# The first feed-forward stage of an eight-stage network, rewritten as a software pipeline over three token tiles

## The edit

`ternary_ffn` takes the place of `quantised_ffn` for this stage; the weights and the arithmetic on each tile stay. VectorE now normalises all eight tiles and quantises four of them ahead of its work on the weights; the row maxima and scales of the first quantisation come four tiles at a time. The other four tiles are quantised in the first four passes of the loop. TensorE has two first products out before the loop; in pass b it does the first product of tile b + 2 and then the second product of tile b - 1. ScalarE does, in pass b, Gelu of b, the copy of the first transpose of b + 2 and the copy of the second transpose of b - 1. VectorE does, in pass b, the second quantisation of b and the end of b - 2. h has three buffers, the scales have one column per tile, the waits that free buffers are written out, the loops are unrolled, and the block is opened with `no_gpsimd_drain=True`. Removed lines are mostly left out, since the functions stand above.

```diff
-def quantised_ffn(nc, g, a, name, w, rms_norm):
...
+def ternary_ffn(nc, g, a, name, w):
...
+        HALF = B // 2
+        z, t1 = st.sb("z", [P, B, D]), st.sb("t1", [P, D])
+        q1, q1T = st.sb("q1", [P, HALF, D], BF16), st.sb("q1T", [P, 2, DC, P], BF16)
+        max1, lim1, inv1, out1 = (st.sb(n, [P, B]) for n in ("max1", "lim1", "inv1", "out1"))
+        h, shifted = st.sb("h", [P, 3, FF]), st.sb("shifted", [P, FF])
+        q2, q2T = st.sb("q2", [P, 2, FF], BF16), st.sb("q2T", [P, 2, FC, P], BF16)
+        max2, lim2, inv2, out2 = (st.sb(n, [P, B]) for n in ("max2", "lim2", "inv2", "out2"))
...
+        w_act, w_pe, w_pool, w_dve, wq_ready, unit, w_mean = ternary_weights(nc, st, g, w, wq, False)
+        with nc.Block(no_gpsimd_drain=True) as block:
...
-                def first_product(b, k):
+                def turn_first(b):
                     pe.wait_ge(q1_ready, b + 1)
+                    if b >= 1:
+                        pe.wait_ge(q1T_ready, b)
                     for c in range(DC):
-                        mm = nc.tensor.transpose(ps_t1[:, c * P:(c + 1) * P], q1[:, k, c * P:(c + 1) * P], g.ident16[:, :])
+                        mm = nc.tensor.transpose(ps_t1[:, c * P:(c + 1) * P], q1[:, b % HALF, c * P:(c + 1) * P],
+                                                 g.ident16[:, :])
                     mm.then_inc(q1_turned, 1)
+                def first_product(b):
+                    k = b % 2
                     pe.wait_ge(q1T_ready, b + 1)
+                    if b >= 2:
+                        pe.wait_ge(gelu_ready, b - 1)
                     for n in range(2):
                         for c in range(DC):
                             mm = nc.tensor.matmul(ps_h[:, k, n * 512:(n + 1) * 512], q1T[:, k, c, :],
                                                   w1q[:, c, n * 512:(n + 1) * 512], start=(c == 0), stop=(c == DC - 1))
                     mm.then_inc(h_ready, 1)
...
+                def turn_second(b):
+                    k = b % 2
                     pe.wait_ge(q2_ready, b + 1)
+                    if b >= 1:
+                        pe.wait_ge(q2T_ready, b)
                     for c in range(FC):
                         mm = nc.tensor.transpose(ps_t2[:, c * P:(c + 1) * P], q2[:, k, c * P:(c + 1) * P], g.ident16[:, :])
                     mm.then_inc(q2_turned, 1)
+                def second_product(b):
+                    k = b % 2
                     pe.wait_ge(q2T_ready, b + 1)
+                    if b >= 2:
+                        pe.wait_ge(x_done, b - 1)
                     for c in range(FC):
                         mm = nc.tensor.matmul(ps_y[:, k, 0:D], q2T[:, k, c, :], w2q[:, c, :],
                                               start=(c == 0), stop=(c == FC - 1))
                     mm.then_inc(y_ready, 1)
+                turn_first(0)
                 pe.wait_ge(wq_ready, 1)
-                first_product(0, 0)
-                steps(pe, step)
+                first_product(0)
+                turn_first(1)
+                first_product(1)
+                for b in range(B + 1):
+                    if b + 2 < B:
+                        turn_first(b + 2)
+                        first_product(b + 2)
+                    if b >= 1:
+                        turn_second(b - 1)
+                        second_product(b - 1)
             @block.scalar
             def _(act):
                 w_act(act)
...
+                def turn_in(b):
                     act.wait_ge(q1_turned, b + 1)
...
+                    if b >= 2:
+                        act.wait_ge(h_ready, b - 1)
+                    nc.scalar.copy(q1T[:, b % 2, :, :].rearrange("p c t -> p (c t)"), ps_t1[:, 0:D]
+                                   ).then_inc(q1T_ready, 1)
+                def gelu(b):
+                    act.wait_ge(h_ready, b + 1)
+                    act.wait_ge(factors, 1 if b < HALF else 2)
+                    if b >= 3:
+                        act.wait_ge(shifted_ready, b - 2)
+                    nc.scalar.activation(h[:, b % 3, :], ps_h[:, b % 2, :], ACT.Gelu, scale=out1[:, b:b + 1]
+                                         ).then_inc(gelu_ready, 1)
+                def turn_out(b):
                     act.wait_ge(q2_turned, b + 1)
...
+                    if b >= 2:
+                        act.wait_ge(y_ready, b - 1)
+                    nc.scalar.copy(q2T[:, b % 2, :, :].rearrange("p c t -> p (c t)"), ps_t2[:, :]).then_inc(q2T_ready, 1)
+                turn_in(0)
+                turn_in(1)
+                for b in range(B + 1):
+                    if b < B:
+                        gelu(b)
+                    if b + 2 < B:
+                        turn_in(b + 2)
+                    if b >= 1:
+                        turn_out(b - 1)
             @block.vector
             def _(dve):
                 means_of_all(nc, g, means_ready)
...
+                dve.wait_ge(rstd_ready, 2)
+                for b in range(B):
+                    nc.vector.tensor_scalar(z[:, b, :], g.X[:, b, :], g.mv[:, b, 0:1], g.rstd[:, b:b + 1],
+                                            ALU.subtract, ALU.mult).then_inc(z_ready, 1)
+                chain_a = Chain(dve, sem_a, 3)
+                def scales_one(n):
+                    s = slice(n * HALF, (n + 1) * HALF)
+                    dve.wait_ge(z_ready, (n + 1) * HALF)
+                    chain_a.start(n)
+                    chain_a.link(nc.vector.tensor_reduce(max1[:, s], z[:, s, :], AX.X, ALU.max, apply_absolute_value=True))
+                    chain_a.link(nc.vector.tensor_scalar(lim1[:, s], max1[:, s], 1e-5, None, ALU.max))
+                    chain_a.link(nc.vector.reciprocal(inv1[:, s], lim1[:, s]))
+                    chain_a.end()
+                def quantise_one(b):
+                    k = b % HALF
+                    if b >= HALF:
+                        dve.wait_ge(q1_turned, b - HALF + 1)
+                    nc.vector.tensor_scalar(z[:, b, :], z[:, b, :], 127.0, inv1[:, b:b + 1], ALU.mult, ALU.mult
+                                            ).then_inc(scale1_ready, 1)
+                    dve.wait_ge(scale1_ready, b + 1)
+                    nc.vector.tensor_scalar(q1[:, k, :], z[:, b, :], MAGIC, MAGIC, ALU.add, ALU.subtract).then_inc(q1_ready, 1)
+                scales_one(0)
+                for b in range(HALF):
+                    quantise_one(b)
                 w_dve(dve, ps_y[:, 0, 0:2])
...
+                nc.vector.tensor_scalar(out1[:, 0:HALF], lim1[:, 0:HALF], unit[:, 0:1], None, ALU.mult
+                                        ).then_inc(factors, 1)
+                scales_one(1)
+                nc.vector.tensor_scalar(out1[:, HALF:B], lim1[:, HALF:B], unit[:, 0:1], None, ALU.mult
+                                        ).then_inc(factors, 1)
+                def scale_two(b):
+                    one = slice(b, b + 1)
                     dve.wait_ge(gelu_ready, b + 1)
...
+                    nc.vector.tensor_reduce(max2[:, one], h[:, b % 3, :], AX.X, ALU.max, apply_absolute_value=True
+                                            ).then_inc(max2_ready, 1)
+                    dve.wait_ge(max2_ready, b + 1)
+                    nc.vector.tensor_scalar(lim2[:, one], max2[:, one], 1e-5, None, ALU.max).then_inc(lim2_ready, 1)
+                    dve.wait_ge(lim2_ready, b + 1)
+                    nc.vector.reciprocal(inv2[:, one], lim2[:, one]).then_inc(scale2_ready, 1)
+                    nc.vector.tensor_scalar(out2[:, one], lim2[:, one], unit[:, 1:2], None, ALU.mult
+                                            ).then_inc(out2_ready, 1)
+                    dve.wait_ge(scale2_ready, b + 1)
+                def round_two(b):
+                    nc.vector.tensor_scalar(shifted[:, :], h[:, b % 3, :], 127.0, inv2[:, b:b + 1], ALU.mult, ALU.mult
+                                            ).then_inc(shifted_ready, 1)
+                    if b >= 2:
+                        dve.wait_ge(q2_turned, b - 1)
+                    dve.wait_ge(shifted_ready, b + 1)
+                    nc.vector.tensor_scalar(q2[:, b % 2, :], shifted[:, :], MAGIC, MAGIC, ALU.add, ALU.subtract
+                                            ).then_inc(q2_ready, 1)
+                def finish(b):
+                    dve.wait_ge(out2_ready, b + 1)
                     dve.wait_ge(y_ready, b + 1)
-                    nc.vector.scalar_tensor_tensor(g.X[:, b, :], ps_y[:, k, 0:D], small[:, k, 11:12], g.X[:, b, :],
+                    nc.vector.scalar_tensor_tensor(g.X[:, b, :], ps_y[:, b % 2, 0:D], out2[:, b:b + 1], g.X[:, b, :],
                                                    ALU.mult, ALU.add).then_inc(x_done, 1)
...
+                def count(b):
+                    dve.wait_ge(x_done, b + 1)
                     stats_of(nc, g, b).then_inc(stats_done, 1)
...
+                for b in range(B + 2):
+                    if b < B:
+                        scale_two(b)
+                        round_two(b)
```

(120 more changed lines are left out.)

## The computation

```python
def _L0_ffn_ref(x, w1, w2):
    EPS = 1e-05
    def _bitlinear(x, w):
        rms = jax.lax.rsqrt(jnp.maximum(jnp.mean(w * w), EPS))
        w_quant = jnp.clip(jnp.round(w * rms), -1.0, 1.0) / rms
        scale = 127.0 / jnp.maximum(jnp.max(jnp.abs(x), axis=-1, keepdims=True), EPS)
        x_quant = jnp.clip(jnp.round(x * scale), -128.0, 127.0) / scale
        return jnp.einsum('bsd,fd->bsf', x_quant, w_quant)
    h = _bitlinear(x, w1)
    h = jax.nn.gelu(h, approximate=False)
    return _bitlinear(h, w2)
...
x = x + _L0_xattn_ref(_layernorm(x, axis=-1), ...)
x = x + _L0_ffn_ref(_layernorm(x, axis=-1), L0_ffn_w1, L0_ffn_w2)
x = x + _L1_xattn_ref(_layernorm(x, axis=-1), ...)
...
```

## Baseline

| what | value |
|---|---|
| time, median of three runs | 1148.18 us |
| the profiled execution: its own time, and its span | 1150.65 us, 1148.9 us |
| stage `ffn0`, from the first layer-norm aggregate to the last statistics | 80.84 to 149.69 us |
| of that, ternary weights on VectorE | 86.97 to 94.49 us |
| of that, the token loop | 94.52 to 149.69 us |
| granted TensorE clock, 96.8 to 109.9 us | 0.51 |
| granted TensorE clock, 109.9 to 122.7 us | 1.00 |
| granted TensorE clock, 122.7 to 129.2, 129.2 to 135.3, 135.3 to 141.4 us | 0.74, 1.00, 0.64 |
| granted TensorE clock, 141.4 to 149.7 us | 0.50 |

### One profiled run, no edit

The page is one execution under the profiler, slowest core; times in us unless marked ns, Lnnn a source line. Parts: engine busy times, 40 slices in busy tenths (PEclk is TensorE's granted clock), DMA queues, the critical chain, the costliest instruction groups (busy, mean ns, idle before and its releaser), DMA issues. The chain is left out here.

```text
span 1148.9 us, 12755 instructions
## 1 busy us (share of the span) xinstructions
PE 779.4 (68%) x4267; PEld 514.7 (45%) x4268; DVE 545.6 (47%) x1152; ACT 311.6 (27%) x516; POOL 348.7 (30%) x327
## 2 busy tenths in 40 slices
PE   4964586999998454798799899995397620387000
PEld 2421244766775233687656455553254310276000
DVE  4878943556556686689251111115435650022332
ACT  2012433444445343355222122221164300011000
POOL 3940005523404453434116200004100057300771
PEclk9975888999998756599579999997689765599555
DMA  9800000000000000000095111112000511295364
GB/s 330 294 16 1 0 0 1 1 1 0 0 1 1 0 1 1 18 2 1 6 389 198 30 46 37 46 33 68 19 2 12 168 61 38 49 282 171 94 96 66
DMA packets 55457, 74.07 MB, mean 64 GB/s; under 512 B 7356, under 2 KB 46343, under 8 KB 55410
## 3 DMA queue, kind: packets, MB, share of 16 engines
q1 hardware_dynamic: 44722, 55.59, 14.7%
q0 software_dynamic: 6144, 13.54, 5.4%
q10 hardware_dynamic: 4544, 4.33, 1.2%
HBM read 54.80 MB, written 21.89 MB: 67 GB/s over the span
## 5 line engine op out<-in xcount | busy, mean ns | idle before, releaser
L2279 PE MATMUL moe_ps_gu<-arena,moe_rowsT 128*128 x184 | 86.7, 615 | 5.8 <-issue 5.0
L1216 PE MATMUL att_ps_s<-att_kbd,att_q_slot 128*128 128x512 f32 x128 | 72.2, 647 | 13.5 <-POOL att_kbd L1116 9.0
L2500 POOL DMA_INDIRECT moe_gate_up<-moe_y_slots,moe_slot x48 | 46.4, 967 | 88.0 <-DMA moe_y_slots<-moe_y 73.7
L2380 DVE TENSOR_TENSOR moe_h<-moe_silu,moe_ps_gu 128x512 f32<-128x512 f32 x23 | 15.8, 688 | 115.3 <-ACT moe_silu L2346 115.3
L1426 DVE TENSOR_REDUCE att_top<-att_ps_s 128x4 f32<-128x512 f32 x64 | 43.9, 686 | 41.1 <-PE att_ps_s L1220 40.2
L2491 POOL DMA_INDIRECT moe_z_slots<-moe_Z,moe_slot x48 | 46.9, 976 | 52.6 <-DVE moe_slot L1982 38.2
L1238 PEld LDWEIGHTS att_ps_o<-att_v,att_pt 128*128 128x128 f32 x512 | 62.2, 192 | 0.9
L2203 POOL DMA_INDIRECT moe_Z<-moe_y_slots,moe_slot x16 | 15.3, 956 | 154.8 <-DMA moe_y_slots<-moe_y 149.2
L1238 PE MATMUL att_ps_o<-att_v,att_pt 128*128 (+1 forms) x512 | 62.0, 249 | 0.0
L120 POOL TENSOR_SCALAR var<-mv 128x8 f32<-128x8 f32 x8 | 2.0, 246 | 196.7 <-DVE mv L128 196.7
L1116 POOL TENSOR_TENSOR att_kbd<-att_k_slot,L_head_mask 128x2048 f32<-128x2048 f32 x16 | 57.4, 3609 | 0.6
(11 more groups left out here) (390 smaller groups left out, 1784.3 us busy)
## 6 DMA issues: line engine op xcount, KB each, us to landing
arena<-in_L_gate_up_dram SPq DMA_DIRECT2D x8, 1024.0 KB, 14.4
moe_gate_up<-in_L_gate_up_dram SPq DMA_DIRECT2D x16, 512.0 KB, 5.9
moe_z_slots<-zeros SPq DMA_DIRECT2D x11, 512.0 KB, 10.8
arena<-in_L_down_dram SPq DMA_DIRECT2D x8, 512.0 KB, 12.8
moe_down<-in_L_down_dram SPq DMA_DIRECT2D x8, 512.0 KB, 8.5
moe_rows<-moe_z_slots SPq DMA_DIRECT2D x8, 384.0 KB, 8.2
moe_y_slots<-moe_y ACTq DMA_DIRECT2D x8, 384.0 KB, 7.0
moe_rows<-moe_z_slots SPq DMA_DIRECT2D x23, 128.0 KB, 2.1
```

The source lines that it names most:

```text
L1216: mm = nc.tensor.matmul(ps_s[:, u % 2, :], q_slot[:, k, c, :], kbd[:, k, c, h0:h0 + 4, :].rearrange("p r t -> p (r t)"), start=True, stop= ...
L2279: mm = nc.tensor.matmul(ps_gu[:, k, which, :], rowsT[:, k, c, :], gate_up_at(e, c, which), start=(c == 0), stop=(c == DC - 1))
L2500: pool.indirect_dma_start(got[:, b % GATHERS, k, :], None, slots.y, bass.IndirectOffsetOnAxis(slot[:, k, b:b + 1], 0),).then_inc(gathered[ ...
```

## Expected

VectorE bounded the loop before, at 6.20 us a tile; afterwards a TensorE and ScalarE ring at about 4.7 us. The stage would end near 144 against 149.7, saving 5.5 us: likeliest 1142.6 us, range 1138.5 to 1146.8.

## On the chip

The edit saved 1.2% of the run time.

The changed kernel takes 1135.44 us, the median of four runs (1134.45 to 1137.58), beside 1149.78 us for the one before in the same comparison. The ratio is 0.9875 with a 95% interval of 0.9843 to 0.9907: faster, by 1.25%. The span of the profiled execution fell from 1148.9 to 1135.8 us.

The account below looks back on a forecast made before the run.

Parts of the forecast that it names:

- VectorE bounds the loop: Token loop before the change: a tile takes 6.20 us at full clock, 5.68 of them VectorE's; afterwards VectorE needs 4.1 to 4.8.
- a ring of TensorE and ScalarE: Token loop after the change: 2.99 + 0.37 + 1.01 and some 0.3 us of hand-overs, 4.7 us a pass at full clock.
- The first quantisation costs 8.5 us in all: VectorE's first quantisation, batched and out of the steady pass: about 8.5 us for eight tiles, against 16.7 before.
- The weights come 5 us later: Before the loop: normalising fits VectorE's idle stretch, the rest delays the weights by about 5 us, to 99.7.
- the first Gelu ends at about 105 us: Start of the loop: after the delayed weights and two more microseconds behind them, the first Gelu ends at about 105.
- The four hand-overs: Waits between TensorE and ScalarE in one turn of the loop, put at some 0.3 us of the 4.7 us.
- the way to the other side: Clock stays at 0.50: ring 7 us in all passes, loop some 11 us more, kernel 1154 us; slower given 0.06.
- The later stages are untouched: Stages behind this one: no change, though their clock may shift by a microsecond or two.

## Review

### Why the prediction had the direction right and the gain too small

The prediction said: VectorE bounds the loop, the change takes most of the first quantisation out of it, a ring of TensorE and ScalarE then bounds it, and 5.5 us are saved; range 1138.5 to 1146.8 us. The kernel took 1135.44 us.

**Main cause of the gain.** The stage is 8.65 us shorter (68.85 to 60.20), because two bounds of a pass fell together. In the kernel before, VectorE needed 6.1 to 6.5 us a tile. With the new order alone, and the first quantisation still tile by tile, VectorE holds the passes at 5.95 us, and the stage takes 66.4 us. With the batched quantisation alone, in the old order, the ring of TensorE and ScalarE holds them at 4.77 us at a granted clock of 1.00, and at 5.4 to 7.3 where it is lower, since the copy of the second transpose stands behind the next tile's Gelu; the stage takes 66.0 us. In the mean over the seven passes both came to 5.2 us. Each half alone thus gives 2.5 to 2.8 us of 68.85, both together 8.65, as passes fall to 3.94 to 4.56 us once the clock is up: 29.85 us for seven passes, against 40.70 before, 36.72 and 36.47. Against that, the start of the stage, with the first batch ahead of the weights, is 3.4 us longer (19.90 to 23.29). Part of the 36.72 is a low clock that the changed kernel had for fewer passes; at 1.00 throughout it would be an estimated 32.3, from 3.63 us for the first pass and 4.77 for the others. The unrolled loop, the third buffer of h and `no_gpsimd_drain=True` are in the changed kernel and in both halves, and were not tested by themselves; from the last statistics to the next stage's first aggregate it is 1.08 us before and 1.14 after, so the last of these shows no gain there.

**VectorE bounds the loop: right.** With its quantisation gone from the pass, a tile costs it 3.94 us, and 4.55 with a batched quantisation in the pass; forecast were 4.1 and 4.8.

**The first quantisation costs 8.5 us in all: too low.** It is 6.62 us ahead of the weights (84.85 to 91.47), 1.67 for the second set of maxima and scales, and 4 x 0.59 in the passes, 10.65 in all, against 8 x 2.09 = 16.7 before. This did no harm to the sum: the start and the passes were forecast with numbers of their own, and both were rather too long than too short.

**The weights come 5 us later, and the first Gelu ends at about 105 us: right within 0.9 us.** The first row maximum of h came 23.29 us into the stage; forecast were 24.2. With the weights put first it came at 24.58, so the early place itself is worth only 1.3 us. The gain is not there.

**A ring of TensorE and ScalarE, two engines that wait for one another in their program orders, then bounds the loop at 4.7 us a pass: the step that failed in the stage.** One turn of it took 4.21 us at a granted clock of 1.00. The sum added the busy times of the matmul groups (2.99 us) to the copies. But where TensorE goes straight on, from the first product to the second transposes and from the second product to the next first transposes, a group shown with 1.04 us is followed by the next after 0.87 (119.27 to 120.14), and one of 1.05 after 0.88: 0.34 us too much in a turn. The four hand-overs took 0.19 us together and not 0.3. The Trainium skill says in "Trainium Kernel Development and Optimization", Performance Expectations, that matmul busy time is a bad metric for how close a kernel is to its roofline, "because matmuls are pipelined"; by that reason, which these rows agree with, it is a bad term in a sum of a chain as well, and starts should be subtracted instead. At 4.21 us the ring lies below VectorE's 4.55 and just above its 3.94, and the last three second products have no first product between them. So at the upper clock VectorE went on setting the pace: in a second trace of the changed kernel, with the clock at 1.00 from 102.6 to 133.0 us, none of the row maxima behind the first had a wait in front, and seven passes took 28.18 us. In the first trace VectorE waited for a Gelu only where the clock was low or had just risen (0.36 and 0.93 us), with a turn of 6.42 us at 0.50 (107.34 to 113.76) against about 7 forecast. From the first row maximum to the end of the eighth quantisation the loop took 33.0 us instead of the 34.6 counted; the prediction does not give its count pass by pass, so how these 1.6 us divide between the ring at the upper and at the lower clock is open.

**The clock: the way to the other side did not come.** The prediction gave 1154 us for a clock that stays at 0.50. It stood there until 115.5 us, and then at 1.00 to the end of the stage, so that the last tile's way out was short too (in a second trace it fell again at about 133 us, and seven passes and tail together took 36.5 us against 36.9). In the kernel before, where TensorE was busy 2.99 of 6.20 us at the upper clock, it fell back twice in the loop. The stage beat the forecast by 3.15 us: 0.9 at the start, 1.6 in the passes and 0.7 in the tail (3.9 us from the last quantisation to the end instead of 4.6), rounded.

**The later stages are untouched, and their clock shifts them by a microsecond or two: the term that took the time out of the range.** The stage's own 8.65 us, off the 1148.18 us that the forecast began from, give 1139.5, inside the range. But the first pair of traces differs by 13.1 us in span, 4.45 more than in the stage. The four runs of the kernel before in that comparison, 1147.51 to 1153.31 us, were all above the median of 19 later ones (1146.76, spread 1140.8 to 1156.8), and by the medians the kernel before was 3.9 us faster and the changed one 2.1 us slower in a second comparison, where the change gave 9.5 us by the ratio (0.9917, 0.9884 to 0.9949). So this excess is in good part the luck of the runs compared. Between two traces of the kernel before, the untouched stage of the int8 attention went from 113.95 to 120.46 us, with the clock at 0.72 and 0.67 and the other engines' busy time unchanged within 0.4 us. With 8 us of idle VectorE work behind the stage, which put the later stages back to within 1.9 us of where they were, the ratio was 0.9984 (0.9948 to 1.0020). So, as far as these runs tell, the gain is in the stage.

**What stays open.** Six traces have the new stage, whole or in part. In five of them everything behind the stage takes 991.0 to 992.5 us, in the sixth 1000.0; in the two traces of the kernel before it is 998.1 and 999.3. That looks like a second gain, but these three long ones come from executions of 1150.65 to 1152.15 us, slow for their kernels. The kernel before also ran in 1140.83 us, a span of 1139.1; less the 150.8 us to the end of the stage and its barrier in its trace, that leaves an estimated 988 us, as short as after the change. The cosine attention by itself takes 76.1 to 76.3 us at a mean granted clock of 0.83 in all six, and 72.9 at 0.87 in the two of before, with the work of the other engines unchanged; why it comes out slower with the new stage was not found. The run with idle work bounds the sum of what later stages gain or lose to about 0.35% (4 us) either way.

### What to carry to other kernels

Before a pipeline is made deeper, write down both bounds of a pass: the busiest engine's work, and the longest ring of engines that wait for one another in program order, at either clock. When they lie close together, removing one pays little and only both pay in full; when the ring's new height is close to the busiest engine's work, as 4.21 us to 3.94 and 4.55 here, count every pass by the higher of the two. Count a ring of matmuls from start to start, and put each copy that releases TensorE ahead of any long activation in ScalarE's program. Where a kernel spreads by 1% from run to run, measure a small change by its own stage and the total by many runs.

### What was not expected of the hardware

Eight independent normalisations of 128x256 on VectorE took 2.67 us in a row, 0.32 us from start to start, though each is shown with 0.41; where the next instruction waited for the result of this one, it started 0.45 us later (94.52 to 94.97). So batching saves even where the elements are the same. Seven row maxima of 1024 columns with no wait between them took 7.97 us, 1.13 each, against 1.25 in the chain.

The untouched int8 attention varied by 6.5 us between two executions of the same kernel, and of its engines only TensorE differed by more than 0.4 us in busy time (95.60 and 103.07, at a mean granted clock of 0.72 and 0.67). The Trainium skill, "TensorE: Matmul & The Clock Gate", Part 1, says that the count of matmuls at the lower clock varies from run to run of one kernel; this pair of traces agrees. It also says that the ramp costs under 1% of a typical span: the 6.5 us are 0.6% of 1150, but that is the difference of one stage between two runs, and what the lower clock costs in all was not measured. The difference is three quarters of what this change is worth.
